# Moving the preparation of the expert stage into the attention stage, and reordering the attention prologue

## What was changed

1. Weights and small tensors of the attention (and nextT, fcols, fc2b of the experts) are loaded at the start of the alignment stage.
2. The prologue of the attention is reordered. GpSimd zeroes Vb in place of VectorE. VectorE applies g1 and b1 for the first group, in place of GpSimd, and does the second norm before the trigonometry. The table for Sin is preloaded. TensorE computes the first position scores between the queries and keys of group 0, and ScalarE's copies follow that order.
3. W2 is loaded after the first group's rows, into the memory of the S tiles, and the eight experts' weights are folded to WN ahead of the first turn.
4. In groups 13 to 15, attnT, the rows of steps 0 and 1 (Hn), and the weights of steps 0 and 1 are loaded. Norms and turns of step 0, and the moments of step 1, are placed between the batches of groups 14 and 15.
5. The last store of the attention is no longer waited for at the end of its block; the expert stage waits for it ahead of loading H3 for step 1. The gelu table is preloaded at the end of ScalarE's attention stage. H3 uses the memory of Hr.

```diff
@@ alignment stage, SyncE
+                    for dst, src in ((wqkvT[:, :], t["wqkvT"]), (wposT[:, :], t["wposT"]), (woutT[:, :], t["woutT"]),
+                                     (cols[:, :], t["cols"]),
+                                     (bout[:, :], t["b_out"].partition_broadcast(128)), (g1[:, :], t["ln1_g"].partition_broadcast(128)),
+                                     (b1[:, :], t["ln1_b"].partition_broadcast(128)), (invf[:, :], t["invf"].partition_broadcast(128)),
+                                     (nextT[:, :], t["nextT"]), (fcols[:, :], t["fcols"]), (c2[:, :], t["fc2b"])):
+                        sp.dma_start(dst, src).then_inc(s_c2, 16)
@@ attention stage, tiles
-            S = [sb2(f"S{s}", [128, HEADS, N]) for s in range(4)]
+            S_all = sb2("S_all", [128, 4, HEADS, N])
+            S = [S_all[:, s, :, :] for s in range(4)]
+            W2 = S_all[:, :, :, :].rearrange("p s h n -> p (s h n)").rearrange("p (e f) -> p e f", f=FF)
@@ attention stage, SyncE
                     load(Hx[0], 0, s_hx[0])
-                    load(Hx[1], GB, s_hx[1])
-                    (loads of the constants)
...
+                    sp.wait_ge(s_hx[0], 16)
+                    for part in range(2):
+                        sp.dma_start(W2[:, 4 * part:4 * part + 4, :],
+                                     t["fc2"][4 * part:4 * part + 4, :, :].rearrange("e d h -> d e h")).then_inc(s_w2[part], 16)
+                    load(Hx[1], GB, s_hx[1])
                     load(Hr[0], 0, s_hr[0])
-                    sp.wait_ge(s_v2w, 5)
+                    sp.wait_ge(s_v2w, 9)
...
+                    def rows_again(s):
+                        sp.wait_ge(s_h2o, (EXPERTS * s + 1) * 16)
+                        sp.dma_start(Hn[s][:, :, :].rearrange("p b d -> p (b d)"), h2_dram[EXPERTS * s, :, :]).then_inc(s_hn[s], 16)
+                    def expert(s):
+                        sp.dma_start(W1[s][:, :], t["fc1T"][0, :, :]).then_inc(s_w[s], 16)
+                        sp.dma_start(c1[s][:, :], t["fc1b"][0, :, :]).then_inc(s_w[s], 16)
+                    def expert_folded(s):
+                        sp.wait_ge(s_cn, 2)
+                        sp.wait_ge(s_wn, EXPERTS)
+                        sp.dma_start(W2n[s][:, :, :].rearrange("h c d -> h (c d)"), WN[:, 0, :]).then_inc(s_w[s], 16)
+                        sp.dma_start(cn2[s][:, :], cn[:, 0:1]).then_inc(s_w[s], 16)
+                            if isinstance(g, int) and g == NG - 3:
+                                if b == 4:
+                                    sp.dma_start(attnT[:, :], t["attnT"]).then_inc(s_c3, 16)
+                                if b == 6:
+                                    rows_again(0)
+                            if isinstance(g, int) and g == NG - 2:
+                                if b in (1, 2):
+                                    expert(b - 1)
+                                if b in (3, 4):
+                                    expert_folded(b - 3)
+                                if b == 6:
+                                    rows_again(1)
...
                     sp.wait_ge(s_h2, NG * 2)
+                    sp.wait_ge(s_h2o, (NG - 1) * 16)
                     sp.dma_start(h2_dram[NG - 1, :, :], Hr[(NG - 1) % 2][:, :, :].rearrange("p b d -> p (b d)")).then_inc(s_h2o, 16)
-                    sp.wait_ge(s_h2o, NG * 16)
@@ attention stage, GpSimd
+                    for s in range(2):
+                        pool.memset(Vb[s][:, :, :, :], 0.0).then_inc(s_v2w, 1)
+                        pool.wait_ge(s_v2w, 6 + 2 * s)
+                        pool.memset(Vb[s][:, :, :, DK:DK + 1], 1.0).then_inc(s_v2w, 1)
...
-                    affine(0, 0)
-                    affine(0, 1)
...
+                            if isinstance(g, int) and g >= NG - 2 and b == 3:
+                                powers_again(2 * (g - NG + 2))
+                            if isinstance(g, int) and g >= NG - 2 and b == 6:
+                                powers_again(2 * (g - NG + 2) + 1)
@@ attention stage, TensorE
+                    def fold(e):
+                        if e % 4 == 0:
+                            pe.wait_ge(s_w2[e // 4], 16)
+                        if e >= 2:
+                            pe.wait_ge(s_wn, e - 1)
+                        for c in range(FC):
+                            last = pe.matmul(psum[2][:, (e % 2) * FF + c * D:(e % 2) * FF + (c + 1) * D], W2[:, e, c * 128:(c + 1) * 128], nextT[:, :],
+                                             start=True, stop=True)
+                        last.then_inc(s_fold, 1)
+                    def turn_rows(z):
+                        if z == 0:
+                            pe.wait_ge(s_fs, NG * GB)
+                        else:
+                            pe.wait_ge(s_a, NG * GB)
+                        pe.wait_ge(s_nf, z + 1)
+                        for b in range(GB):
+                            last = pe.transpose(psum[z][:, b * N:(b + 1) * N], (XF, NN)[z][:, b, :], ident[:, :])
+                        last.then_inc(s_tp, 1)
-                    for half in range(2):
-                        turn_x(0, half)
-                        queries(0, half)
+                    pe.wait_ge(s_c2, 16 * NC2)
+                    pe.matmul(psum[1][:, 0:EXPERTS], nextT[:, :], c2[:, :], start=True, stop=True).then_inc(s_cn, 1)
+                    for e in range(EXPERTS):
+                        fold(e)
+                    turn_x(0, 0)
+                    queries(0, 0)
+                    (turn of trig, matmul with wposT)
+                    pe.wait_ge(s_pos, 2)
+                    position_alone(0)
+                    turn_x(0, 1)
+                    position_alone(1)
+                    queries(0, 1)
+                    position_alone(2)
                     keys(0, 0)
                     keys(0, 1)
-                    pe.wait_ge(s_pos, 2)
-                    position_alone(0)
+                    scores((0, 0, 0), (0, 0, 3), 3 * PAIR + 2 * PAIR)
                     values(0, 0)
-                    position_alone(1)
+                    scores((0, 0, 1), (0, 0, 4), AT_START)
                     values(0, 1)
-                    position_alone(2)
-                    scores((0, 0, 0), (0, 0, 3), 3 * PAIR + 2 * PAIR)
-                    scores((0, 0, 1), (0, 0, 4), AT_START)
...
+                            if isinstance(g, int) and g == NG - 1 and b == 5:
+                                turn_rows(0)
...
                     rounds(pe, round_)
+                    turn_rows(1)
                     turn_sums(NG - 1, GB - 1)
@@ attention stage, ScalarE
+                    act.preload_act_table_set("trig_and_small")
                     act.wait_ge(s_c2, 16 * NC2)
+                    act.wait_ge(s_cn, 1)
+                    act.activation(cn[:, :], psum[1][:, 0:EXPERTS], ACT.Identity, bias=fcols[:, 3:4]).then_inc(s_cn, 1)
+                    for e in range(EXPERTS):
+                        keep(e)
+                    apply_x(0, 0)
+                    copy_x(0, 0)
+                    apply_x(0, 1)
...
+                            if isinstance(g, int) and g == NG - 1 and b == 6:
+                                act.wait_ge(s_tp, 1)
+                                act.activation(XFT[:, :], psum[0][:, :], ACT.Copy).then_inc(s_ft, 1)
...
                     copy_sums(NG - 1, GB - 1)
+                    act.wait_ge(s_tp, 2)
+                    act.activation(NT[:, :], psum[1][:, :], ACT.Identity, scale=fcols[:, 0:1], bias=fcols[:, 1:2]).then_inc(s_ft, 1)
                     copy_o(NG - 1, 1)
+                    act.preload_act_table_set("gelu_and_others")
@@ attention stage, VectorE
                     norm_h(0, 0, 0)
                     norm_h(0, 0, 1)
                     v.tensor_scalar(first_[:, 0:1], mv[0][:, 0, 1:2], EPS, None, ALU.add).then_inc(s_fin, 1)
-                    for s in range(2):
-                        link(v.memset(Vb[s][:, :, :, :], 0.0))
-                        link(v.memset(Vb[s][:, :, :, DK:DK + 1], 1.0))
                     scale_h(0, 0, 0)
                     scale_h(0, 0, 1)
+                    v.wait_ge(s_c2, 16 * NC2)
+                    v.wait_ge(s_y0, 2)
+                    for half in range(2):
+                        rows = Y[:, 4 * half:4 * half + 4, :]
+                        v.tensor_tensor(rows, rows, g1[:, :].unsqueeze(1).to_broadcast([128, 4, D]), ALU.mult).then_inc(s_yg, 1)
+                        v.wait_ge(s_yg, half + 1)
+                        v.tensor_tensor(rows, rows, b1[:, :].unsqueeze(1).to_broadcast([128, 4, D]), ALU.add).then_inc(s_y, 1)
+                    norm_y(0, 0)
+                    norm_y(0, 1)
+                    v.wait_ge(s_fpow, 1)
                     (trigonometry)
-                    norm_y(0, 0)
-                    norm_y(0, 1)
...
+                            if isinstance(g, int) and g >= NG - 2 and b == 1:
+                                moments_again(g - NG + 2)
```

(218 more changed lines are left out.)

## The computation

```
h = _L0_tok_ref(x, itok, ...)                      # gradient of a soft alignment, (128, 128, 128)
h = h + _L0_attn_ref(_layernorm(h), ...)
h = h + _L0_ffn_ref(_layernorm(h), ...)

# attention, on inputs = layernorm(h)
pos_emb = concat([sin(inputs[0, :, 0] * inv_freq), cos(...)])
xn = layer_norm(layer_norm(inputs, ln1), ln2)
q, k, v = split(xn @ W_qkv.T, 3)
p = pos_emb @ W_pos.T
scores = ((q + u) @ k + rel_shift((q + v_bias) @ p)) / sqrt(DK)
out = softmax(scores) @ v @ W_out.T + b_out

# experts, on x = layernorm(h); MICRO_BATCHES = 2, E = 8
x_attn = normed @ attn_w.T + attn_b + xf
h1 = gelu(tok @ fc1_w[e].T + fc1_b[e])
y = h1 @ fc2_w[e].T + fc2_b[e]
out = gelu(y @ next_w.T + next_b)
```

## Where the time went without the edit

| | |
|---|---|
| time, median of 3 (lowest to highest) | 1491.89 us (1488.66 to 1496.12) |
| time of the profiled execution | 1493.23 us |
| its span | 1491.3 us |
| PE busy | 1131.9 us, 76% |
| DVE busy | 1077.1 us, 72% |
| ACT busy | 759.1 us, 51% |
| POOL busy | 471.0 us, 32% |
| DMA moved | 236.78 MB, mean 159 GB/s |

### Its profile

One profiled execution on the slowest core, in us unless ns is written; L12 is line 12 of the kernel. 1 busy time (PEld: TensorE's weight loads), 2 busy tenths in 40 slices (PEclk: granted clock), 3 DMA queues, 4 the chain that ended last, 5 costly groups with the idle time before them and its releaser, 6 DMA issues. The chain is left out here.

```text
span 1491.3 us, 23567 instructions
## 1 busy us (share of the span) xinstructions
PE 1131.9 (76%) x7945; PEld 643.3 (43%) x7945; DVE 1077.1 (72%) x2678; ACT 759.1 (51%) x1122; POOL 471.0 (32%) x304
## 2 busy tenths in 40 slices
PE   5687888500001888988888988998897799999998
PEld 2333333200000455555555655555564544444443
DVE  4899999999986278777787788778765455544552
ACT  5433233200002477777777877777773444444443
POOL 0000000000004266666666666666643111111110
PEclk9999899855555599999999999999999899999999
DMA  4112111024432478888888888888885433333331
GB/s 116 47 57 110 61 57 57 0 88 175 176 119 79 145 218 254 246 242 252 259 253 254 242 241 251 256 248 252 231 243 159 159 114 113 112 102 99 110 104 51
DMA packets 211080, 236.78 MB, mean 159 GB/s; under 512 B 13005, under 2 KB 194765, under 8 KB 209485
## 3 DMA queue, kind: packets, MB, share of 16 engines
q1 hardware_dynamic: 211021, 236.02, 51.5%
HBM read 126.36 MB, written 105.43 MB: 155 GB/s over the span
## 5 line engine op out<-in xcount | busy, mean ns | idle before, releaser
L752 POOL TENSOR_TENSOR S<-S,mx 128x1024 f32<-128x1024 f32 x128 | 242.7, 1896 | 253.0 <-DVE mx L1162 253.0
L1158 DVE TENSOR_TENSOR S<-bank,BD 128x1024 f32<-128x1024 f32 x128 | 156.4, 1222 | 84.4 <-PE bank L858 79.9
L858 PE MATMUL bank<-KTm,QU 32*128 32x256 f32 x1024 | 184.2, 433 | 20.9 <-PE bank L858 20.5
L1035 ACT ACTIVATE FS<-bank 128x1024 f32<-128x1024 f32 x128 | 145.7, 1138 | 102.5 <-PE bank L858 100.9
L858 PE MATMUL bank<-Pm,QV 32*128 32x256 f32 x1024 | 187.3, 439 | 5.6 <-DVE S L1158 2.8
L1162 DVE TENSOR_REDUCE mx<-S 128x8 f32<-128x1024 f32 x128 | 156.2, 1220 | 4.4
L1041 ACT ACTIVATE PT<-bank 128x1024 f32<-128x1024 f32 x128 | 131.2, 1025 | 26.1 <-PE bank L910 22.4
L1512 ACT ACTIVATE HG<-bank,c 128x512 f32<-128x512 f32 x128 | 87.9, 687 | 105.8 <-PE bank L1408 102.5
L794 PE MATMUL bank<-ident,trig 128*128 128x128 f32 x1 | 0.4, 445 | 185.5 <-ACT trig L1046 185.5
L727 POOL MEMSET mhalf<- 128x8 f32 x1 | 0.1, 104 | 446.1 <-POOLq L176 446.1
L910 PE MATMUL bank<-ident,S 128*128 128x128 f32 x1024 | 138.4, 279 | 3.3 <-POOL S L752 3.3
(11 more groups left out here) (187 smaller groups left out, 2375.8 us busy)
## 6 DMA issues: line engine op xcount, KB each, us to landing
f_dram<-FS SPq DMA_DIRECT2D x128, 516.0 KB, 4.4
BD<-f_dram SPq DMA_DIRECT2D x128, 512.0 KB, 5.5
kk_dram<-KK SPq DMA_DIRECT2D x6, 2056.0 KB, 6.3
KK<-kk_dram SPq DMA_DIRECT2D x6, 2056.0 KB, 9.3
h_dram<-late SPq DMA_DIRECT2D x16, 512.0 KB, 3.6
Hx<-h_dram SPq DMA_DIRECT2D x16, 512.0 KB, 6.3
Hr<-h_dram SPq DMA_DIRECT2D x16, 512.0 KB, 6.5
h_dram<-Hr SPq DMA_DIRECT2D x16, 512.0 KB, 6.9
```

Source lines behind the costliest of these rows:

```text
L752: pool.tensor_tensor(S[b % 4][:, :, :], S[b % 4][:, :, :], mx[:, b % 4, :].unsqueeze(2).to_broadcast([128, HEADS, N]), ALU.subtract).then_ ...
L858: return pe.matmul(bank[:, 2 * r * N:2 * (r + 1) * N], left[rows, :], right[rows, :, :], start=True, stop=True)
L1035: act.activation(FS[b % 4][:, :, 1:N + 1, :].rearrange("p a c z -> p a z c"), psum[0][:, :].rearrange("p (a z c) -> p a z c", a=HEADS // 2 ...
L1158: v.tensor_tensor(S[b % 4][:, :, :].rearrange("p (a z) k -> p a z k", z=2), psum[1][:, :].rearrange("p (a z k) -> p a z k", a=HEADS // 2, ...
```

## On the chip

The kernel now needs 0.89% more time.

The changed kernel took 1505.9 us (median; 1504.5 to 1506.49), the one before 1492.37 us: a ratio of 1.0089, 95% interval 1.0063 to 1.0116. It is slower by 13.5 us, under 1% but clear of the noise, where about 30 us of gain was forecast. The profiled execution took 1505.94 us, its span is 1504.0 us.

What follows compares the result with a forecast made beforehand. It took both ends of the attention stage to be bound by latency, not throughput. Seam -23.5, front -12, folding +1 and moved work +5 gave -29.5, so 1462 us; it predicted 1463 us, range 1452 to 1476.

Steps and rivals of the forecast that it cites:

- The attention prologue: Front of the attention: Vb memsets off VectorE, reordered chain, first scores at about 496 in place of 508.17; 12 us saved.
- the folding: Folding ahead of TensorE's first turn: ends near 471, when the first turn is ready; about 1 us lost.
- The seam between attention and experts: Last attention write to first expert projection: of 24.5 us all but a 1 us stage boundary moves forward; 23.5 us back.
- The moved work in the last groups: Last groups: VectorE about 10 us, ScalarE 2.2 us, some 2.5 MB of loads; half the transfer hides, 5 us charged.
- the sum: Whole kernel: seam, prologue, folding and moved work give -23.5 - 12 + 1 + 5 = -29.5, so 1462 us.
- The one way to end slower that was named: In-order queues of last groups: stalls over 6 us per batch, 48 us in all, 1510 us; slower got 0.02.

## Looking back

### Why the prediction was wrong

**The main cause of the result.** The change puts 133 more instructions ahead of TensorE's group loop in the middle of the attention. The loop itself, 1671 instructions, is the same, but TensorE's code comes in blocks of 256 instructions (packets of 16 KB), and the loop now lies across eight of them in place of seven. From then on each pass fetches its code again: 69 code packets in place of 33, nine more for each of the passes 2 to 5. At each of these four branches back TensorE stands still twice, about 4 us each time, and then runs in part at half clock (mean granted clock 0.77 in the 10 us behind one of them, where the kernel before has 1.00). Groups at a branch are 50 to 53 us apart in place of 40.2 us. Together the loop lost 42 us. Two runs show the cause, each with instructions that do nothing, put where TensorE idles long before the loop. With 133 of them and nothing else, the kernel before went from 1492.6 to 1536.1 us, +43.5 us, with 70 code packets. With 123 of them, which bring the loop to its old place in a block, the changed kernel took 1460.8 us in place of 1505.9, with 34 code packets. So the change is worth -31.8 us (1492.6 to 1460.8) with the loop well placed, and -30.2 us (1536.1 to 1505.9) with it badly placed; the two effects add to within 2 us. The count of blocks is not the whole rule: with 192 empty instructions the changed kernel's loop touches eight blocks too, but it stalled at two of the four branches only and took 1474.1 us, measured once. Why is open.

The Trainium skill, page "Runtime: NRT & Kernel Launch", section "Instruction fetch mechanics", says that TensorE holds 2048 instructions, refilled in blocks of 256, and that a taken branch to code that is not held forces a fetch that the engine waits for. The trace agrees with the block, 256 instructions in a packet of 16 KB, and with the wait: 3.5 to 4.7 us each time, with "issue" as its cause. The size was not measured; 2048 instructions are eight blocks, and the loop that lay across eight did not stay whole. The section also says that there is no instruction cache that benefits from locality; here the measurement decides otherwise, since the well placed loop of 6.53 blocks made all five passes with 33 packets for the whole program.

**The attention prologue: 12 us saved, less 1 for the folding.** Right: the first scores came 13.9 us earlier (508.17 to 494.31), where 11 net was forecast. Folding took 9.14 us on TensorE and ended at 467.6; ScalarE's last copy of it ended at 468.3, some 1.6 us behind the second norm of the first group (466.7), on which the next step also waited.

**The seam between attention and experts: 23.5 us given back.** Right. From the last residual to the first projection it was 25.2 us and is 1.7 us, a difference of 23.5 us. Measured to the end of the span, 22.7 us are left in the changed kernel and 23.8 us in the well placed one.

**The moved work in the last groups: 5 us charged, for 10 us of VectorE, 2.2 of ScalarE and 2.5 MB of loads, half hidden.** Right in size: 5.3 us, and 5.7 us in the well placed kernel. By their sizes the loads are 2.2 MB, 9 us at the 240 GB/s that the forecast took. In the windows of the well placed kernel VectorE is all but full where some of the moved norms stand, and TensorE's clock falls there and behind it, where the kernel before has 1.00 throughout its last groups (columns: stretch, length, busy PE, PEld, DVE, ACT, POOL, clock, DMA share, GB/s):

```profile
1102.00:1114.00 12.00, 9.54 (x100) 6.66 (x99) 11.29 (x37) 5.62 (x8) 3.79 (x2) 0.85 1.02 313
1114.00:1126.00 12.00, 11.72 (x96) 7.98 (x94) 7.88 (x11) 5.46 (x7) 8.47 (x5) 0.72 0.60 173
```

VectorE is busy for 11.29 of 12 us and the DMA share is 1.02 at once; which of the two holds the groups back was not separated.

**The failed step is the sum: it has no term for the loop.** It read -23.5 - 12 + 1 + 5 = -29.5, seam, prologue, folding and moved work. It thereby put the loop between the two ends at nothing, without giving a reason; the loop's source is untouched. Source is not placement: in place of that 0, refetching the code cost +42 us in the loop. The three sizes that were forecast came out near what was measured, and with the loop well placed the change took 1460.8 us against the 1463 forecast. The one way to end slower that was named, stalls of the in-order queues in the last groups, gave 1510 us, near the measured time by luck. It did not happen: the last groups lost 5.3 us, not 48. Of the chances, 0.95 went to faster and 0.02 to slower, which left next to none for something that acts outside the code that was changed.

### What to carry to other kernels

When a change adds or moves instructions ahead of a long hardware loop of TensorE, count that loop's instructions and compare the code packets in the two profiles. (Loops of other engines were not tried.) This loop of 6.53 blocks lost 10 to 12.5 us at each branch back by its place alone. Empty instructions where the engine waits anyway are a cheap test, and a remedy if they move the loop to a good place: 64 and 123 did, 192 did only in part. A comparison of two versions whose loops lie differently measures the place as well as the idea: a change that is worth -31 us was measured here as +13.5 us.

### What the runs showed of the hardware

- Whether a loop of 1671 TensorE instructions fetched its code again depended on its place. At two places it did not (that of the kernel before, which the changed one with 123 empty instructions shares, and that with 64: 33 or 34 code packets in the whole execution). At one place it fetched nine blocks at each of the passes 2 to 5 (the changed kernel as it is, and the kernel before with 133 empty instructions: 69 and 70 packets). At another it fetched about nine at every other pass (192 empty instructions: 52 packets, two stalls).
- A stall of about 4 us, twice, went with a loss of 10 to 12.5 us for each branch. The granted clock fell to half during the first of the two stalls looked at closely and was back at full 5 us after the second (mean 0.77 in the 10 us behind the second), and the engines that live on TensorE's results waited, ScalarE up to 10.1 us for the transposes. How the loss beyond the two stalls divides between these was not measured.
- Ending a stage without waiting for its last store, with the work of the next one prepared, brought the next stage's first matmul 1.0 us behind VectorE's last instruction of the stage before (1188.16 to 1189.17).
